# Nine of sixteen products on VectorE in a state-space chunk, with five moves of work elsewhere in a fused block

### What does this kernel compute?

```python
def mamba(x):                      # 4 x 4096 positions, 256 channels, all float32
    u, res = split(x @ in_proj.T)  # 512 channels each
    u = silu(causal_conv4(u) + conv_b)
    dt, Bm, Cm = split(u @ x_proj.T)            # 16, 16, 16
    delta = softplus(dt @ dt_proj.T + dt_b)
    # scan over positions, 16 states for each of 512 channels:
    #   state = exp(delta * A) * state + delta * B * u
    #   y     = sum over states of state * C
    y = (scan(...) + u * D) * silu(res)
    return y @ out_proj.T

x = x + mamba(layernorm(x))
t = layernorm(x)                                # 16384 positions
scores = graph_attention(t, edges)              # 1,048,576 edges + loops, 4 heads x 4 experts
g = gates(top2_softmax(scores))                 # 4 gates for each position
out = x + sum(g[e] * (gelu(t @ W1[e] + b1[e]) @ W2[e] + b2[e]) for e in range(4))
```

### Which lines change?

In the state-space part `BY_VECTOR` gains step 0, so that VectorE makes nine of the sixteen products; `total` of step 6 is issued behind `conv2`, ahead of `conv3` and `var2`; the sum of `delta` 3 moves from step 11 to 12; `centre2` moves to the end of step 5, `norm2` from the end of step 8 to that of step 9, `square2` one place later. In the edge part each one-hot batch is made in two halves. `MORE` goes from 2 to 1 and `LATE` from 6 to 7. The gates are ordered by expert, and four transposes of 128 x 128, one copy and one transfer replace 128 transposes of 128 x 4, 32 copies and 32 transfers.

```diff
--- before.py
+++ after.py
@@ -29,7 +29,7 @@
 COLS = NODES // P
 REAL_KEPT, USED_KEPT, BLOCK = 128, 336, 1024
 REPEATS = EC // BLOCK * USED_KEPT
-PER_STEP, SIDE = 16, 4
+PER_STEP, SIDE, PARTS = 16, 4, 2
 SPAN = 2048
 HEAD_W = LEAVES + 1
 SEARCH_AT, SEARCH_OPS = 3 + NODES // SPAN, 9
@@ -70,9 +70,9 @@
     then(v.tensor_scalar(high, tmp_high, float((OFF + NODES) // P), None, ALU.subtract))
 
 
-def one_hot(v, out, digits, values):
-
-    shape = [P, PER_STEP // SIDE, P, SIDE]
+def one_hot(v, out, digits, values, sides=PER_STEP // SIDE):
+
+    shape = [P, sides, P, SIDE]
     each = digits.rearrange("p (g c) -> p g c", c=SIDE)[:, :, None, :].to_broadcast(shape)
     return v.tensor_tensor(out, each, values[:, None, :, :].to_broadcast(shape), ALU.is_equal)
 
@@ -565,15 +565,16 @@
             ("res1", 12, 1), ("res2", 14, 0), ("res3", 14, 2)]
 PE_STEP = {name: step for name, step, _ in PE_ORDER}
 SLOT = {name: slot for name, _, slot in PE_ORDER}
-BY_VECTOR = [s for s in range(STEPS) if s % 2 == 1]
+BY_VECTOR = sorted([s for s in range(STEPS) if s % 2 == 1] + [0])
 BY_GPSIMD = [s for s in range(STEPS) if s not in BY_VECTOR]
-PE_SUM = {9: (0,), 10: (1, 2), 11: (3,)}
-
-VEC_MID = {"centre": 1, "centre2": 5, "du0": 11, "du1": 12, "du3": 14}
-VEC_END = {"norm": 2, "norm2": 8, "du2": 12}
+PE_SUM = {9: (0,), 10: (1, 2), 12: (3,)}
+TOTAL_BEHIND = {6: "conv2"}
+
+VEC_MID = {"centre": 1, "du0": 11, "du1": 12, "du3": 14}
+VEC_END = {"norm": 2, "centre2": 5, "norm2": 9, "du2": 12}
 
 ACT_AT = {"square": (2, 1), "rstd": (2, 3), "x2_0": (3, 3), "x2_1": (4, 3), "u_out0": (5, 0), "u_out1": (5, 1), "u_out2": (5, 3), "u_out3": (6, 1),
-          "square2": (6, 2), "u_silu01": (7, 3), "u_silu23": (8, 3), "rstd2": (9, 0), "dbc_out": (9, 3), "soft0": (10, 1),
+          "square2": (6, 3), "u_silu01": (7, 3), "u_silu23": (8, 3), "rstd2": (9, 0), "dbc_out": (9, 3), "soft0": (10, 1),
           "h_out": (10, 3), "soft1": (11, 0), "soft2": (12, 0), "copy0": (12, 1), "soft3": (12, 3), "copy1": (13, 0), "copy2": (13, 2),
           "res_silu01": (14, 2), "copy3": (14, 3), "res_silu23": (2, 0)}
 OF_POST = ("x2_0", "x2_1", "centre2", "norm2", "square2", "rstd2", "h_out")
@@ -988,9 +989,13 @@
                         if b.pre:
                             for d in PE_SUM.get(s, ()):
                                 delta_sum(b, d)
+                        counted = False
                         for name in b.order:
                             if PE_STEP[name] == s:
                                 use(b, name)
+                                if TOTAL_BEHIND.get(s) == name and b.scan:
+                                    total(b.i, s)
+                                    counted = True
                         if s == 0 and b.post:
                             total(b.i - 1, STEPS - 1)
                         if b.scan and s == 0:
@@ -999,7 +1004,8 @@
                                 pe.wait_ge(products_v, b.i * len(BY_VECTOR))
                             spread(b, BY_VECTOR[0])
                         if b.scan and s < STEPS - 1:
-                            total(b.i, s)
+                            if not counted:
+                                total(b.i, s)
                             if s in BY_VECTOR[:-1]:
                                 spread(b, BY_VECTOR[BY_VECTOR.index(s) + 1])
                 bodies(pe, run)
@@ -1164,7 +1170,7 @@
 
 UNDER_RUNS, UNDER_ROWS, IN_SORT, UNDER_LEAVES, BEFORE_EDGES = 6, 8, 11, 1, 14
 FIXED_CHUNKS, IN_CHAIN = 6, 6
-IN_GATES, LATE, MORE = 4, 6, 2
+IN_GATES, LATE, MORE = 4, 7, 1
 EARLY = CHUNKS - LATE
 assert BEFORE_EDGES + FIXED_CHUNKS + MORE + IN_GATES == EARLY
 ROWS_IN_SORT = 30
@@ -1416,9 +1422,12 @@
                     for b in range(first, last):
                         if b >= 2:
                             dve.wait_ge(hot_used, b - 1)
-                        cols = slice(b * PER_STEP, (b + 1) * PER_STEP)
-                        one_hot(v, low_hot[b % 2][:, :, :, :], repeat_low[:, cols], values[:, :, :]).then_inc(hot_made, 1)
-                        one_hot(v, high_hot[b % 2][:, :, :, :], repeat_high[:, cols], values[:, :, :]).then_inc(hot_made, 1)
+                        for part in range(PARTS):
+                            sides = PER_STEP // SIDE // PARTS
+                            cols = slice(b * PER_STEP + part * sides * SIDE, b * PER_STEP + (part + 1) * sides * SIDE)
+                            groups = slice(part * sides, (part + 1) * sides)
+                            one_hot(v, low_hot[b % 2][:, groups, :, :], repeat_low[:, cols], values[:, :, :], sides).then_inc(hot_made, 1)
+                            one_hot(v, high_hot[b % 2][:, groups, :, :], repeat_high[:, cols], values[:, :, :], sides).then_inc(hot_made, 1)
                 dve.wait_ge(const, 7)
                 then(v.tensor_copy(values[:, :, :], node_ramp[:, :, None].to_broadcast([P, P, SIDE])))
                 dve.wait_ge(repeats_loaded, 16)
@@ -1549,7 +1558,7 @@
                 def hots(first, last):
 
                     for b in range(first, last):
-                        pe.wait_ge(hot_made, 2 * b + 2)
+                        pe.wait_ge(hot_made, 2 * PARTS * (b + 1))
                         for c in range(PER_STEP):
                             mm = nc.tensor.matmul(ps_repeats[:, 0:NT], low_hot[b % 2][:, c // SIDE, :, c % SIDE], high_hot[b % 2][:, c // SIDE, :, c % SIDE],
                                                   start=(b == 0 and c == 0), stop=(b == HOTS - 1 and c == PER_STEP - 1))
@@ -1666,10 +1675,10 @@
     mean, var = sb("node_mean", [P, NT]), sb("node_var", [P, NT])
     sc, ties = sb("expert_scores", [P, K4]), sb("ties", [P, EXPERTS * EXPERTS])
     rank, top = sb("rank", [P, K4]), sb("top", [P, NT])
-    gt = [sb(f"gates_t{k}", [EXPERTS, 512]) for k in range(4)]
+    by_expert, gt = sb("gates_by_expert", [P, EXPERTS, NT]), sb("gates_t", [P, EXPERTS, P])
     loaded, gathered, steps, exps = sem("node_loaded"), sem("seg_gathered"), sem("gate_steps"), sem("node_exps")
     var_made, gates_t, gates_out = sem("var_made"), sem("gates_transposed"), sem("gates_out")
-    stored = [sem(f"gates_stored{k}") for k in range(4)]
+    stored = sem("gates_stored")
     tie_made, weights_ready, gates_made = sem("ties_made"), sem("node_exponents"), sem("gates_made")
 
     with nc.Block() as block:
@@ -1679,11 +1688,9 @@
             sp.dma_start(last_row[:, :], tables["src"][NODES - 1:NODES, :].to_broadcast([P, SRC_F])).then_inc(loaded, 16)
             for t, d in ((gamma, w["gamma"]), (beta, w["beta"]), (bias, w["b_gat"])):
                 sp.dma_start(t[:, :], d.to_broadcast([P, GH])).then_inc(loaded, 16)
-            for k in range(NT // 4):
-                sp.wait_ge(gates_out, k + 1)
-                sp.dma_start(gates_dram[:, k * 512:(k + 1) * 512], gt[k % 4][:, :]).then_inc(stored[k % 4], 16)
-            for k in range(4):
-                sp.wait_ge(stored[k], NT // 16 * 16)
+            sp.wait_ge(gates_out, 1)
+            sp.dma_start(gates_dram.rearrange("e (k p) -> k e p", p=P), gt[:, :, :]).then_inc(stored, 16)
+            sp.wait_ge(stored, 16)
 
         @block.gpsimd
         def _(pool):
@@ -1782,12 +1789,9 @@
             do(v.tensor_tensor(sc[:, :], sc[:, :], rank[:, :], ALU.mult))
             do(v.tensor_reduce(top[:, :], kh(sc[:, :]), AX, ALU.add))
             do(v.reciprocal(top[:, :], top[:, :]))
-            v.tensor_tensor(kh(sc[:, :]), kh(sc[:, :]), over_h(top[:, :]), ALU.mult).then_inc(gates_made, 1)
-            for k in range(NT // 4):
-                dve.wait_ge(gates_t, 4 * k + 4)
-                if k >= 4:
-                    dve.wait_ge(stored[k % 4], k // 4 * 16)
-                v.tensor_copy(gt[k % 4][:, :], psc[k % 2][0:EXPERTS, :]).then_inc(gates_out, 1)
+            v.tensor_tensor(by_expert[:, :, :].rearrange("p e k -> p k e"), kh(sc[:, :]), over_h(top[:, :]), ALU.mult).then_inc(gates_made, 1)
+            dve.wait_ge(gates_t, EXPERTS)
+            v.tensor_copy(gt[:, :, :], psc[0][:, :].rearrange("k (e p) -> k e p", p=P)).then_inc(gates_out, 1)
 
         @block.scalar
         def _(act):
@@ -1822,10 +1826,8 @@
                 for k in range(UNITS + LAG):
                     early.products(pe, c, k)
             pe.wait_ge(gates_made, 1)
-            for k in range(NT):
-                if k % 4 == 0 and k >= 8:
-                    pe.wait_ge(gates_out, k // 4 - 1)
-                nc.tensor.transpose(psc[k // 4 % 2][0:EXPERTS, (k % 4) * P:(k % 4 + 1) * P], sc[:, k * EXPERTS:(k + 1) * EXPERTS], ident[:, :]).then_inc(gates_t, 1)
+            for e in range(EXPERTS):
+                nc.tensor.transpose(psc[0][:, e * P:(e + 1) * P], by_expert[:, e, :], ident[:, :]).then_inc(gates_t, 1)
 
 Y_RING = 4
 
```

### What did one profiled run look like?

One profiled execution on the slowest core, in us unless ns is written; L12 is line 12 of the kernel. 1 busy time (PEld: TensorE's weight loads), 2 busy tenths in 40 slices (PEclk: granted clock), 3 DMA queues, 4 the chain that ended last, 5 costly groups with the idle time before them and its releaser, 6 DMA issues. The chain is left out here.

```text
span 6319.0 us, 62072 instructions
## 1 busy us (share of the span) xinstructions
PE 5384.1 (85%) x16436; PEld 2197.0 (35%) x16436; DVE 5001.3 (79%) x5285; ACT 3190.7 (50%) x5160; POOL 4502.5 (71%) x1746
## 2 busy tenths in 40 slices
PE   7888898888889888888888759998789877968996
PEld 2232222322323222232222224444657533423442
DVE  4989989999998999999999969998766544321788
ACT  5767677776776767777677622222001122222221
POOL 5999999999999999999999920000778777746000
PEclk8888887888878888788887879999789989989998
DMA  4445444444444444444444451111210222221497
GB/s 96 108 102 117 105 111 107 106 113 107 108 107 105 113 107 108 107 110 109 107 108 107 111 210 47 50 53 44 49 38 19 46 44 50 52 54 49 172 348 290
DMA packets 298324, 647.08 MB, mean 102 GB/s; under 512 B 123010, under 2 KB 137858, under 8 KB 292258
## 3 DMA queue, kind: packets, MB, share of 16 engines
q1 hardware_dynamic: 244034, 535.14, 33.3%
q10 hardware_dynamic: 20448, 76.56, 3.1%
q0 software_dynamic: 33536, 32.32, 2.7%
HBM read 240.27 MB, written 135.07 MB: 59 GB/s over the span
## 5 line engine op out<-in xcount | busy, mean ns | idle before, releaser
L858 DVE TENSOR_TENSOR_SCAN hb<-da,carry,hb 128x512 f32<-128x512 f32 x2048 | 2481.7, 1264 | 171.1 <-ACT da L1116 160.7
L770 POOL TENSOR_TENSOR hb<-delta_du_by_state,b_by_state 128x2048 f32<-128x2048 f32 x512 | 2312.2, 4535 | 177.6 <-PE psy L983 102.2
L1116 ACT ACTIVATE da<-delta_du_by_state,a_by_state 128x512 f32<-128x512 f32 x2048 | 1373.5, 684 | 543.0 <-DVE hb L858 475.1
L775 POOL TENSOR_TENSOR hb<-hb,c_by_state 128x2048 f32<-128x2048 f32 x256 | 1157.0, 4520 | 41.9 <-ACT carry L1130 40.6
L1186 POOL DMA_INDIRECT src_rows<-node_src,s_idx x512 | 551.5, 1077 | 856.1 <-DMA s_idx<-edge_src_sorted 700.4
L1242 ACT ACTIVATE e_hid<-e_up,b 128x512 f32<-128x512 f32 x512 | 350.7, 687 | 1529.6 <-PE e_up L1224 1525.1
L1224 PE MATMUL e_up<-e_xn,w 128*128 128x512 f32 x2048 | 1006.0, 617 | 58.4 <-DMA e_xn<-x_normed 40.4
L983 PE MATMUL psy<-hb,fold 128*32 128x512 f32 x4096 | 684.1, 747 | 407.0 <-POOL hb L775 252.5
L1233 PE MATMUL e_down<-e_hid,w 128*128 128x512 f32 x2048 | 968.0, 597 | 39.2 <-ACT e_hid L1242 39.2
L1224 PEld LDWEIGHTS e_up<-e_xn,w 128*128 128x128 f32 x2048 | 400.1, 200 | 526.0 <-issue 523.1
L841 DVE TENSOR_TENSOR hb<-hb,c_spread 128x2048 f32<-128x2048 f32 x256 | 578.5, 2260 | 0.4 <-ACT carry L1130 0.4
(11 more groups left out here) (325 smaller groups left out, 5942.8 us busy)
## 6 DMA issues: line engine op xcount, KB each, us to landing
delta_du_by_state<-delta_du SPq DMA_DIRECT2D x2048, 128.0 KB, 2.4
early_expert_outputs<-e_y ACTq DMA_DIRECT2D x104, 512.0 KB, 2.6
y_in<-early_expert_outputs SPq DMA_DIRECT2D x26, 2048.0 KB, 17.9
b_by_state<-b_c_rows SPq DMA_DIRECT2D x128, 256.0 KB, 5.2
y_gates<-gates SPq DMA_DIRECT2D x32, 1024.0 KB, 13.7
x_in<-in_x SPq DMA_DIRECT2D x32, 512.0 KB, 3.8
c_by_state<-b_c_rows SPq DMA_DIRECT2D x128, 128.0 KB, 5.6
x<-in_x SPq DMA_DIRECT2D x32, 512.0 KB, 3.6
```

What stands on the lines that cost most here:

```text
L770: g.tensor_tensor(hb[s % 4][:, :, :], rep[d % 2][:, :, 1, :], bt[par][:, gr:gr + 1, :].to_broadcast([P, QB, T]), ALU.mult).then_inc(dbu_ma ...
L775: g.tensor_tensor(hb[s % 4][:, :, :], hb[s % 4][:, :, :], ct[par][:, gr // 2:gr // 2 + 1, :].to_broadcast([P, QB, T]), ALU.mult).then_inc( ...
L858: v.tensor_tensor_scan(hb[s % 4][:, q, :], da[DA_OF[e]][:, :], hb[s % 4][:, q, :], carry[:, QB * d + q, gr:gr + 1], ALU.mult, ALU.add).the ...
L1116: f(da[DA_OF[e]][:, :], rep[d % 2][:, q, 0, :], ACT.Exp, scale=a_rep[:, QB * d + q, gr:gr + 1]).then_inc(da_made, 1)
```

### How fast was the old version?

| | before |
|---|---|
| median of three runs | 6323.09 us |
| profiled execution, its own time | 6320.8 us |
| its span in the trace | 6319.0 us |
| TensorE matmul busy | 5384.1 us (85%) |
| VectorE busy | 5001.3 us (79%) |
| GpSimd busy | 4502.5 us (71%) |
| ScalarE busy | 3190.7 us (50%) |
| mean granted TensorE clock | 0.863 of full speed |
| state-space part | 0 to about 3740 us |
| VectorE, GpSimd busy in 1900 to 2800 us | 824.3, 861.2 us |
| edge chunks end | about 5657 us |
| merge begins | about 5938 us |

### Did it help?

The edit cost 0.69% of the run time.

The changed kernel takes 6363.30 us (median of four runs, 6357.45 to 6367.39) against 6318.82 us before: a ratio of 1.0069, with a 95% interval of 1.0051 to 1.0086. It is slower, where 6250 us was forecast. The profiled execution took 6359.35 us, its span is 6357.6 us, the mean granted clock of TensorE 0.868.

What follows compares the result with a forecast made beforehand. VectorE was taken to bound the state-space part: 30 us less there, 43 at the edges and about 20 at the gates, the merge keeping about 43 of the latter 63. Expected 6250 us, range 6195 to 6300.

Steps and rivals of the forecast that it cites:

- the waits of VectorE in the state-space part: State-space part, before centring (80.4 us) and scaling (35.6 us): 100 of 116 us recovered; with the product, 30 us less.
- the ninth product: State-space part: the product moved to VectorE costs 2.26 us in each of 32 chunks, 72 us in all.
- GpSimd's freed 4.5 us a chunk: State-space part: counted as nothing, since GpSimd's next input needs step 0's total, made by VectorE at about the same time.
- slow case: No waits recovered, product costs 72 us, PE queue delays totals another us a chunk, merge returns 30: 6415 us; slower 0.07.
- The dropped expert chunk: Ahead of the last two edge chunks: frees TensorE some 55 us earlier; stage ends near 5613, not 5657, 43 us less.
- the one-hot halves: Edge part: they act where GpSimd's gathers set the pace, so they were counted as nothing.
- Gates and merge: Gates: four transposes and one copy save about 20 us. Merge: seventh expert chunk returns, keeping about 43 of 63 us.

### Why was the prediction wrong?

**The direction turned on the waits of VectorE in the state-space part.** The prediction charged the ninth product at 2.26 us in each of 32 chunks, 72 us, and set against it 100 of the 116 us that VectorE had waited before the centring and the scaling of the second norm. The second is the step that failed: those waits went, others took their place, and none of the 100 us came back. With eight products again and both moved steps in place, the part ended 39.8 us later than before the change. Nor were 116 us there to be had: 19.1 of them (14.6 and 4.5) stood behind the last chunk, where the changed kernel waits 14.1 and 4.5 us too. The first figure lies between what the product cost the part by itself in the kernel before, 56.7 us, and among all the other moves, 96.6. From 1000 to 3400 us VectorE ran 1364 scans before and 1313 after, 64 to a chunk, so a chunk took 112.6 and takes 117.0 us; VectorE's idle time in it rose from 9.5 to 11.5 us (202.8 us for 21.3 chunks, 235.0 for 20.5). The product's 2.26 and 1.9 of idle time make 4.2 of the 4.4 us.

The waits changed their name because behind the centring VectorE still depends on TensorE, through ScalarE. One chunk of the kernel before, VectorE (start, duration, [idle before]):

```profile
1916.49 0.69 DVE L847 TENSOR_TENSOR sres<-psy,sres 128x512 f32<-128x512 f32 x1
1919.42 1.22 DVE L826 TENSOR_TENSOR xn<-x,psg 128x1024 f32<-128x1024 f32 x1 [2.25 <-PE psg L961]
1920.56 5.98 DVE L858 TENSOR_TENSOR_SCAN hb<-da,carry,hb 128x512 f32<-128x512 f32 x5
```

The same place of a chunk in the changed kernel, VectorE and then ScalarE:

```profile
1989.11 0.69 DVE L848 TENSOR_TENSOR sres<-psy,sres 128x512 f32<-128x512 f32 x1 [0.25 <-PE psy L984]
1989.71 2.45 DVE L859 TENSOR_TENSOR_SCAN hb<-da,carry,hb 128x512 f32<-128x512 f32 x2
1992.08 1.19 DVE L827 TENSOR_TENSOR xn<-x,psg 128x1024 f32<-128x1024 f32 x1
1994.97 3.67 DVE L859 TENSOR_TENSOR_SCAN hb<-da,carry,hb 128x512 f32<-128x512 f32 x3 [1.70 <-ACT da L1122]
```

```profile
1993.76 0.60 ACT L1039 ACTIVATE upre<-psg 128x512 f32<-128x512 f32 x1 [3.70 <-PE psg L962]
1994.25 0.69 ACT L1122 ACTIVATE da<-delta_du_by_state,a_by_state 128x512 f32<-128x512 f32 x1
```

Before, VectorE waited 2.25 us for TensorE's mean and ran five scans on end behind it, for ScalarE had had the pause to make their decays. Now two scans come before the centring, and VectorE meets a decay that isn't there: it stands in ScalarE's queue behind the copy of `upre`, which waits 3.70 us for TensorE. ScalarE's wait there is an old one: before these copies it waited 185.1 us in 93 waits before the change and 184.0 in 93 after it, and VectorE had stood in the centring's wait meanwhile. With eight products and the scaling of the second norm at its old place, so that of the state-space changes only the other moves were left, the part still took 28 us more than before. Some of that may lie in the total of step 6, which goes ahead of `conv3`; the groups of ScalarE, 100 to 3700 us, before and after:

```profile
L1039 ACT ACTIVATE u<-psg,conv_b 128x512 f32<-128x512 f32 x124 | 79.5, 686 | 1.2 <-PE psg L961 0.5
```

```profile
L1045 ACT ACTIVATE u<-psg,conv_b 128x512 f32<-128x512 f32 x124 | 81.8, 685 | 52.1 <-PE psg L962 51.4
```

How the 28 us divide among these moves was not run.

**The main cause of the measured outcome is the ninth product.** Taken out alone it brings the changed kernel from 6363.3 to 6269.3 us, faster than before, and the state-space part 96.6 of its 136.4 us back. Taken from step 12 instead of step 0, with the same work on each engine, 59 us of the loss stay and 37 go. So about 59 us go with the work given to VectorE, less than its 72, and 37 with the place. The 37 us belong to this order of the rest: given step 0 in the kernel before and nothing else changed, VectorE cost the part 56.7 us in all; with the other moves but the second norm's scaling at its old place it cost 68.2. The 136.4 us are thus 28.5 for the moved centring, total, sum and square, 68.2 for the product beside them, 11.3 for the later scaling, and 28.4 that only product and later scaling together cost. Why those two cost more together is open. What the place does shows on TensorE. At step 0 the spread of C for step 1 has to wait until the bank is free, behind the total, on the stretch where TensorE then has no pause until the projections are done. TensorE, one chunk before the change:

```profile
1895.12 1.93 PE L983 MATMUL psy<-hb,fold 128*32 128x512 f32 x8 [7.90 <-POOL hb L775]
1896.98 2.99 PE L961 MATMUL psg<-sq,mean_w 128*128 128x512 f32 x4
...
1904.19 1.06 PE L983 MATMUL psy<-hb,fold 128*32 128x512 f32 x8
```

And after it:

```profile
1964.37 1.94 PE L984 MATMUL psy<-hb,fold 128*32 128x512 f32 x8 [7.14 <-DVE hb L842]
1966.23 2.07 PE L967 MATMUL c_spread<-dt_b_c,sel 32*128 32x512 f32 x2
1968.23 3.78 PE L962 MATMUL psg<-sq,mean_w 128*128 128x512 f32 x4
...
1976.81 1.06 PE L984 MATMUL psy<-hb,fold 128*32 128x512 f32 x8
```

From total to total it takes 12.4 us instead of 9.1. The spread comes one total after a pause of 7.14 us, and the granted clock over it was 0.50, the lower level of 1.2 GHz, so it costs 2.07 us there; at full clock the same spread took 1.12 us a step later. The mean behind it ran wholly at 0.50 too and took 3.78 us; before, with a granted clock of 0.66 over it, it took 2.99. Moving that spread behind the total with eight products, with no work added, cost 125 us. So this place is shown to cost time; how much of the 37 us it is, and why it was so much more there, is open.

**GpSimd's freed 4.5 us a chunk bring nothing.** This held: with 145 us of products less, its waits for totals and carries grew instead (from 142.8 to 416.3 us before its two kinds of product, 100 to 3700 us).

**The later scaling.** The prediction had this only in its slow case: TensorE's queue stops at the product that reads the second norm until that is scaled. It does, for 109.5 us in 30 chunks. Undone alone it gave the part 40 us back with nine products; with eight, the part ended only 11 us later for it (3742.2 against 3730.9).

**The edges: forecast 43 us less, measured 97.** The dropped expert chunk in front of the last two edge chunks gave 42 us, as reckoned from the last gathers. The mis-sized term is the one-hot halves, put at nothing because GpSimd's gathers set the pace. They do, and the halves make the gathers faster: with whole batches put back (and eight products), sort and edges took 47 to 56 us longer than in the kernels with halves, and the 512 row gathers 556.2 us where eight products with halves had 526.7. The groups of GpSimd from 4300 to 5700 us (busy, mean ns of one), before and then after, show where:

```profile
L1186 POOL DMA_INDIRECT src_rows<-node_src,s_idx x512 | 551.5, 1077 | 856.1 <-DMA s_idx<-edge_src_sorted 700.4 <-issue 155.7
L1356 POOL DMA_INDIRECT a_dst_at_starts<-node_a_dst,g_start_idx x128 | 182.6, 1426 | 55.8 <-issue 41.4 <-DVE none L1455 14.4
```

```profile
L1192 POOL DMA_INDIRECT src_rows<-node_src,s_idx x512 | 523.9, 1023 | 856.2 <-DMA s_idx<-edge_src_sorted 700.5 <-issue 155.7
L1362 POOL DMA_INDIRECT a_dst_at_starts<-node_a_dst,g_start_idx x128 | 162.7, 1271 | 70.2 <-issue 41.3 <-DVE none L1464 28.9
```

The gathers of the sort (`beats` and `even`) fell as well, from 163.9 to 129.1 us. The four groups lost 82 us together, and the idle time before the last three rose by 30, which leaves 52 us.

**Gates and merge** came as forecast: 19.2 us less for four transposes and one copy (20 forecast), and 18.6 us given back in the merge (20), where TensorE now works until 15 us before the end.

### What carries over to other kernels?

A wait in front of an instruction is not time to be had by moving the instruction: ask what the engine would meet next if it didn't wait, and whether the engine that it waited for is the one that sets the pace; here 97 us of waits went and VectorE's idle time still rose, from 9.5 to 11.5 us a chunk. Before an operation moves to the bounding engine, charge its full time and look at what its helper operations (here the spread of C) do to the order of another engine's queue. Taking only the ninth product out turned a loss of 0.7% into a gain of 0.9%.

### What did the runs show of the hardware?

VectorE's bf16 comparisons hold up GpSimd's indirect transfers that begin during them. A gather takes 0.94 us by itself. The kernel before, GpSimd and then VectorE in the same few microseconds:

```profile
5007.60 1.01 POOL L1186 DMA_INDIRECT src_rows<-node_src,s_idx  x1 [0.30 <-issue]
5008.92 1.97 POOL L1186 DMA_INDIRECT src_rows<-node_src,s_idx  x1 [0.30 <-issue]
5011.19 1.96 POOL L1186 DMA_INDIRECT src_rows<-node_src,s_idx  x1 [0.30 <-issue]
5013.46 0.94 POOL L1186 DMA_INDIRECT src_rows<-node_src,s_idx  x1 [0.30 <-issue]
...
5020.96 0.94 POOL L1186 DMA_INDIRECT src_rows<-node_src,s_idx  x1 [0.30 <-issue]
```

```profile
5008.85 1.22 DVE L77 TENSOR_TENSOR low_hot<-repeat_low,values 128x2048 bf16<-128x2048 bf16 x1
5009.99 1.22 DVE L77 TENSOR_TENSOR high_hot<-repeat_high,values 128x2048 bf16<-128x2048 bf16 x1
5011.12 1.22 DVE L77 TENSOR_TENSOR low_hot<-repeat_low,values 128x2048 bf16<-128x2048 bf16 x1
...
5020.97 1.25 DVE L77 TENSOR_TENSOR high_hot<-repeat_high,values 128x2048 bf16<-128x2048 bf16 x1
```

The gather of 5008.92 begins 0.07 us after a comparison and ends at 5010.89, 0.82 us after that comparison; so does the next long one. The gather of 5020.96 begins just before its comparison and takes 0.94 us. Of all 512 row gathers of the kernel before, 37 began inside a comparison (at least 0.04 us after its start and 0.15 us before its end): they took 1.76 us in the mean and ended 0.81 to 0.85 us after it. With halves of 0.68 to 0.73 us 17 did, took 1.19 us in the mean and ended 0.81 to 0.84 us after theirs. Over the 0.94 us of an undisturbed gather that is 30 us before and 4 us after, nearly all of the 27.6 us that these gathers gained. The placing transfers met by halves took 1.50 instead of 1.97 us. The Trainium skill, page "SBUF — State Buffer", section "SBUF: two separate sides", says that a VectorE operation with two inputs in SBUF and a GpSimd operation that reads SBUF exclude each other for a whole instruction. The trace agrees in one direction: both inputs of these comparisons are in SBUF, the gathers read their indices there, and a gather that begins inside a comparison ends 0.81 to 0.85 us after it. In the other direction it shows no such wait: the comparison that began 0.01 us after a gather took 1.25 us instead of 1.22.
